# A graph layer's edge sort: one-hots and code products of several columns in one two-tensor VectorE instruction, without ScalarE

### What does this kernel compute?

```python
h = layernorm(x)
h_self = h @ W_self.T + b_self
H_all = einsum('rod,nd->rno', W_rel, h) + b_rel[:, None, :]      # 16 relations
agg = segment_sum(H_all[rel, tails], heads, 2500) + segment_sum(H_all[rel + 8, heads], tails, 2500)
x = x + relu(h_self + agg)
y = layernorm(x)
k = sum(y[:, 0:1] > [-1.5, -1, -.5, 0, .5, 1, 1.5], axis=-1)      # bin 0..7 of each row
x = x + y @ W_ffn[k]                                              # each row with the matrix of its bin
```

### What does the change do?

The codes and the one-hots become fp16 tiles in which the 3 to 5 columns of a step are the innermost index. Two `tensor_tensor` comparisons make all row and all column one-hots of a step from a new iota tile that repeats each number five times, and two `tensor_tensor` products replace ScalarE's multiplications. TensorE then reads every fifth, fourth or third element (a stride of 10, 8 or 6 bytes), for the weights and for the moving side. The number of elements, matmuls and steps stays.

```diff
-        code_hi0, code_lo0 = sb("code_hi0", [P, ECP], F32), sb("code_lo0", [P, ECP], F32)
+        code_hi0, code_lo0 = sb("code_hi0", [P, ECP], F16), sb("code_lo0", [P, ECP], F16)
...
-        ohc = sb("ohc", [P, SLOTS, WIN], F16)
-        ohr = sb("ohr", [P, SLOTS, 2, P], F16)
+        ohc = sb("ohc", [P, 2, WIN * COLS], F16)
+        ohr = sb("ohr", [P, 2, 2, P * COLS], F16)
+        iota_c = sb("iota_c", [P, WIN, COLS], F16)
...
+        def by_column(tile, n, m):
+
+            return tile[:, 0:n * m].rearrange("p (n c) -> p n c", c=m)
...
-            def multiply_codes(n, u, perm):
...
-                for v in range(cols[u]):
-                    s = (u % 2) * 5 + v
-                    f = perm_column(perm, n, u, v)
-                    nc.scalar.activation(ohr[:, s, 1, :], ohr[:, s, 0, :], ACT.Copy, scale=e_lo[d][:, bass.ds(f, 1)])
-                    last = nc.scalar.activation(ohr[:, s, 0, :], ohr[:, s, 0, :], ACT.Copy,
-                                                scale=e_hi[d][:, bass.ds(f, 1)])
-                last.then_inc(code_ready, 1)
...
             def permute(n, u, perm):
                 cols, win = perm[4:6]
                 pe.wait_ge(code_ready, perm_step(perm, n, u) + 1)
-                for v in range(cols[u]):
-                    s = (u % 2) * 5 + v
+                m = cols[u]
+                hot = by_column(ohc[:, u % 2, :], win, m)
+                for v in range(m):
                     for h in range(2):
-                        mm = nc.tensor.matmul(pm[h][:, 0:win], ohr[:, s, h, :], ohc[:, s, 0:win], start=False,
+                        coded = by_column(ohr[:, u % 2, 1 - h, :], P, m)
+                        mm = nc.tensor.matmul(pm[h][:, 0:win], coded[:, :, v], hot[:, :, v], start=False,
                                               stop=False, skip_group_check=True)
                 mm.then_inc(code_used, 1)
...
+            V.tensor_copy(iota_c[:, :, :], iota_i[:, :].rearrange("p (n a) -> p n a", a=1).broadcast_to([P, WIN, COLS]))
...
                 dve.wait_ge(code_used, perm_step(perm, n, u) - back + 3)
-                for v in range(cols[u]):
-                    s = (u % 2) * 5 + v
-                    f = perm_column(perm, n, u, v)
-                    V.tensor_scalar(ohr[:, s, 0, :], iota_h[:, 0:P], e_row[d][:, bass.ds(f, 1)], None, ALU.is_equal)
-                    last = V.tensor_scalar(ohc[:, s, 0:win], iota_h[:, 0:win], e_col[d][:, bass.ds(f, 1)], None,
-                                           ALU.is_equal)
-                last.then_inc(hot_ready, 1)
+                m, f = cols[u], perm_column(perm, n, u, 0)
+
+                def across(codes, k):
+                    return codes[:, bass.ds(f, m)].rearrange("p (a c) -> p a c", a=1).broadcast_to([P, k, m])
+
+                hot = by_column(ohr[:, u % 2, 0, :], P, m)
+                V.tensor_tensor(hot, iota_c[:, 0:P, 0:m], across(e_row[d], P), ALU.is_equal).then_inc(codes_of, 1)
+                V.tensor_tensor(by_column(ohc[:, u % 2, :], win, m), iota_c[:, 0:win, 0:m], across(e_col[d], win),
+                                ALU.is_equal)
+                dve.wait_ge(codes_of, perm_step(perm, n, u) + 1)
+                dve.nop(nofuse=True)
+                V.tensor_tensor(by_column(ohr[:, u % 2, 1, :], P, m), hot, across(e_hi[d], P), ALU.mult)
+                V.tensor_tensor(hot, hot, across(e_lo[d], P),
+                                ALU.mult).then_inc(code_ready, 1)
```

More of the change, by code:

```diff
@@ L53 @@
          (1, 300, 75, 18, (5, 5, 5, 4), 364)]
-SLOTS = 10
+COLS = 5
 SELF_ITS = NT // 2
@@ L135, in build @@
         bias = sb("bias", [P, 2, D], F32)
-        code_hi0, code_lo0 = sb("code_hi0", [P, ECP], F32), sb("code_lo0", [P, ECP], F32)
+        code_hi0, code_lo0 = sb("code_hi0", [P, ECP], F16), sb("code_lo0", [P, ECP], F16)
         c1 = 28672
-        e_hi = [code_hi0[:, :], big[:, c1:c1 + 2 * ECP].bitcast(F32)]
-        e_lo = [code_lo0[:, :], big[:, c1 + 2 * ECP:c1 + 4 * ECP].bitcast(F32)]
+        e_hi = [code_hi0[:, :], big[:, c1:c1 + ECP]]
+        e_lo = [code_lo0[:, :], big[:, c1 + 2 * ECP:c1 + 3 * ECP]]
         e_row = [big[:, c:c + ECP] for c in (32768, c1 + 4 * ECP)]
@@ L182, in build @@
         fbin = sb("fbin", [1, FT], I32)
-        ohrf = ohr[:, :, :, :].rearrange("p s h n -> p (s h n)").bitcast(F32)
+        ohrf = ohc[:, :, :].rearrange("p s n -> p (s n)").bitcast(F32)
         fsa = ohrf[:, 0:4 * P].rearrange("p (s n) -> p s n", s=4)
         fsc = ohrf[:, 4 * P:4 * (P + FT)].rearrange("p (s n) -> p s n", s=4)
+        def by_column(tile, n, m):
+            return tile[:, 0:n * m].rearrange("p (n c) -> p n c", c=m)
         bank = [ctx.enter_context(nc.psum_tensor(f"bank{i}", [P, D], F32)) for i in range(8)]
@@ L223, in build @@
         rank = sem("rank")
-        hot_ready = sem("hot_ready")
+        codes_of = sem("codes_of")
         code_ready = sem("code_ready")
@@ L485, in row_high @@
                                      scale=2.0 ** -14).then_inc(proj_hi, 1)
-            def multiply_codes(n, u, perm):
-                d, cols = perm[0], perm[4]
-                act.wait_ge(hot_ready, perm_step(perm, n, u) + 1)
-                act.nop(nofuse=True)
-                for v in range(cols[u]):
-                    s = (u % 2) * 5 + v
-                    f = perm_column(perm, n, u, v)
-                    nc.scalar.activation(ohr[:, s, 1, :], ohr[:, s, 0, :], ACT.Copy, scale=e_lo[d][:, bass.ds(f, 1)])
-                    last = nc.scalar.activation(ohr[:, s, 0, :], ohr[:, s, 0, :], ACT.Copy,
-                                                scale=e_hi[d][:, bass.ds(f, 1)])
-                last.then_inc(code_ready, 1)
             def iteration(w, nxt, q, perm, chunk):
@@ L505, in iteration @@
                         w_high(nxt, 4 * (w + 1) + q, q)
-                    if perm and u < len(perm[4]):
-                        multiply_codes(ITS * (w - 1) + q, u, perm)
                     if chunk or u < 2:
@@ L533, in _ @@
                 for u in range(STEPS):
-                    multiply_codes(PERMS[3][2] + i, u, PERMS[3])
                     if u % 2 == 0:
                         put_bias(SELF, 2 * i + u // 2 + 2, u // 2)
-            with act.Fori(PERMS[3][2] + SELF_ITS - 1, PERMS[3][2] + PERMS[3][3]) as n:
-                for u in range(STEPS):
-                    multiply_codes(n, u, PERMS[3])
             for u in range(4):
```

### What did one profiled run look like?

How to read it: one execution, slowest core, us unless ns; L and a number is a source line. 1 busy time by engine, 2 the same in 40 slices (tenths; PEclk the granted TensorE clock), 3 DMA queues, 4 the chain that set the end, 5 groups by cost and what they waited for, 6 DMA issues and landing times.

```text
span 2901.2 us, 57108 instructions
## 1 busy us (share of the span) xinstructions
PE 2313.6 (80%) x10466; PEld 1002.8 (35%) x10467; DVE 1927.6 (66%) x5937; ACT 1333.3 (46%) x3423; POOL 1476.3 (51%) x1644
## 2 busy tenths in 40 slices
PE   2699998998999998888888988887766666677267
PEld 1344444443444444444444444333221111110043
DVE  8686456798777777777767778877764444444731
ACT  4567776676555555455545556554430000000232
POOL 0000000001677777666666657777777777777244
PEclk9999999999999999999999999998985656655579
DMA  8322222223777877797777776666668767667744
GB/s 280 116 94 88 89 89 80 79 88 106 225 249 239 247 246 240 225 221 240 228 213 232 243 181 187 195 205 200 195 190 210 216 207 216 207 195 186 211 166 151
DMA packets 225819, 541.98 MB, mean 187 GB/s; under 512 B 31813, under 2 KB 64581, under 8 KB 225730
## 3 DMA queue, kind: packets, MB, share of 16 engines
q0 software_dynamic: 118592, 387.95, 46.9%
q1 hardware_dynamic: 107138, 153.09, 15.1%
HBM read 441.41 MB, written 101.71 MB: 187 GB/s over the span
## 4 chain that ended last, share of the span: by engine, by line
PE 33%; POOL 21%; issue 18%; DVE 14%; DVEq 6%; DMA 5%; ACT 3%; POOLq 0%; ACTq 0%; SPq 0%
POOL gath L383 19%; PE bank L664 7%; PE bank L652 5%; PE bank L654 5%; PE bank L653 5%; PE bank L690 4%; PE bank L692 4%; DVEq L1042 3%; DVE ohc L1028 3%; DVE ohr L1027 2%; DMA gath<-table,gidr 2%; DVE work L899 2%; DMA gath<-ffn_rows,fgi 1%; ACT trow L484 1%; DVE oh L1036 1%
## 5 line engine op out<-in xcount | busy, mean ns | idle before, releaser
L383 POOL DMA_INDIRECT gath<-table,gidr x1404 | 1353.9, 964 | 505.1 <-issue 380.1
L690 PE MATMUL bank<-gath,oh 128*128 128x512 f16 x1404 | 609.3, 434 | 369.8 <-DMA gath<-table,gidr 253.6
L1046 DVE SCALAR_TENSOR_TENSOR acc<-bank,ex,acc 128x512 f32 x702 | 526.9, 751 | 503.8 <-PE bank L692 400.7
L692 PE MATMUL bank<-gath,oh 128*128 128x512 f16 x1404 | 617.9, 440 | 0.0
L652 PE MATMUL bank<-big 128*128 128x512 f16 x1360 | 519.7, 382 | 8.5 <-ACT bank L472 7.8
L653 PE MATMUL bank<-big 128*128 128x512 f16 x1360 | 519.1, 382 | 0.0
L654 PE MATMUL bank<-big 128*128 128x512 f16 x1360 | 518.3, 381 | 0.0
L664 PE MATMUL bank<-ohc,ohr 128*128 128x388 f16 (+3 forms) x2544 | 444.4, 320 | 32.3 <-ACT ohr L496 32.3
L690 PEld LDWEIGHTS bank<-gath,oh 128*128 128x128 f16 x1404 | 139.8, 100 | 858.5 <-DMA gath<-table,gidr 361.8
L484 ACT ACTIVATE trow<-bank 128x512 f16<-128x512 f32 x320 | 189.9, 593 | 510.7 <-PE bank L654 510.5
L1028 DVE TENSOR_SCALAR ohc<-iota_h,big 128x388 f16<-128x388 f16 (+3 forms) x1272 | 418.2, 330 | 0.0
(11 more groups left out here) (182 smaller groups left out, 1505.1 us busy)
## 6 DMA issues: line engine op xcount, KB each, us to landing
table<-trow SPq DMA_DIRECT2D x320, 256.0 KB, 2.3
gath<-table,gidr POOLq DMA_INDIRECT x1404, 3.8
big<-in_L_gnn_W_rel SPq DMA_DIRECT2D x16, 1024.0 KB, 5.5
wstage<-in_L_gnn_W_rel SPq DMA_DIRECT2D x60, 256.0 KB, 3.8
big<-in_L_ffn_W SPq DMA_DIRECT2D x8, 1024.0 KB, 5.6
ffn_rows<-acc SPq DMA_DIRECT2D x20, 256.0 KB, 2.1
ffn_rows<-trow SPq DMA_DIRECT2D x20, 256.0 KB, 2.0
gath<-in_x SPq DMA_DIRECT2D x19, 256.0 KB, 2.9
```

Of the source, the lines that this page charges most:

```text
L383: pool.indirect_dma_start(out=gath[:, v * 2 * D:(v + 1) * 2 * D], out_offset=None, in_=table[d].ap(), in_offset=bass.IndirectOffsetOnAxis( ...
L690: nc.tensor.matmul(ps, oh[:, v, :], gath[:, v * 2 * D:v * 2 * D + D], start=(v % GT == 0), stop=False)
L692: nc.tensor.matmul(ps, oh[:, v, :], gath[:, v * 2 * D + D:(v + 1) * 2 * D], start=False, stop=(v % GT == GT - 1)).then_inc(agg, 1)
L1046: V.scalar_tensor_tensor(out=tile, in0=ag[v // GT % 3][:, :], scalar=agg_scale, in1=tile, op0=ALU.mult, op1=ALU.add).then_inc(agg_read, 1)
```

### What were the times without the change?

| | |
|---|---|
| time, median of 3 | 2910.42 us |
| span of the profiled execution | 2901.2 us |
| TensorE matmul busy | 2313.6 us (80%) |
| VectorE busy | 1927.6 us (66%) |
| ScalarE busy | 1333.3 us (46%), of it 988 us the code products (L495, L496) |
| GpSimd busy | 1476.3 us (51%), of it 1353.9 us issuing 1404 gathers |
| VectorE: row one-hots L1027, column one-hots L1028, 1272 of each | 319.6 us, 418.2 us |
| TensorE: permutation matmuls L664 | 2544, mean 320 ns, 444.4 us |
| the idle before them that ended with ScalarE | 32.3 us |
| 260 to 480 us (no ranking, no sums): waits of L664 for ScalarE | 13.9 us |
| 620 to 700 us (ranking): busy of TensorE, VectorE, ScalarE | 74.71, 73.05, 59.11 of 80 us |
| 1765 to 2150 us: waits of the sums' matmuls for gathered rows | 74.4 us |

### What happened to the run time?

Change in run time: +12.5%.

The kernel takes 3270.89 us (3270.58 to 3272.41, 3 runs) where it took 2910.42 us: 360 us slower, and above the range of 2900 to 3040 us. The ratio over the fast runs is 1.1251, 95% interval 1.1233 to 1.1268; the two medians alone give 1.124, and the spans of the two profiled executions, 2901.2 and 3268.8 us, lie 367.6 us apart.

The account below looks back on a forecast made before the run. TensorE sets the permutation's pace, held up by VectorE from 700 us, with gathers setting it from 1765 us: 2910 + 45 + 20 - 12 = 2963 us, between 2900 and 3040, chance of slower 0.82.

Parts of the forecast that it names:

- the sum: Whole kernel: 2910 us before, plus 45 and 20 for longer VectorE steps, minus 12 of ScalarE waits, gives 2963 us.
- TensorE's matmuls stay as they are: Permutation, about 165 to 2155 us: unstated assumption that the matmuls keep their old time; no term for them.
- strided reads could slow TensorE: Permutation matmuls: named only as a possibility on the slow side, without a size or a chance of its own.
- Longer VectorE steps set back the one-hots of the sums by 0.5 us a step, 45 us in all: 700 to 1765 us: five-column step 2.4 against 1.91 us; +40 us on 81 waiting steps, +45 with some new waits.
- Where VectorE also ranks edges its longer steps cost 20 us, and the waits for ScalarE's products that vanish give back 12: Ranking: VectorE full, 15 iterations of three steps add about 20 us; about 12 of 32.3 us ScalarE waits come back.
- From 1765 us on the gathers set the pace and hide the rest: Last part of the permutation, from 1765 us: gathers set the pace, so longer VectorE steps there add nothing.
- nearly all off the path: 700 to 1765 us: TensorE waited 4.4 us for ScalarE's products, so removing their 988 us saves little.

### Why was the prediction wrong?

The main cause of the 360 us is TensorE reading the moving side of the permutation's matmuls, the column one-hots, with a step of 6, 8 or 10 bytes. With VectorE's work kept and only TensorE's reads put back to a step of one element the kernel took 2983.6 us; with the weights alone strided 2981.7 us; with the moving side alone strided 3262.0 us, against 2903.7 us for the kernel before beside them. The matmuls' mean time went from 320 to 521 ns with the change and back to 323 ns without strides. The direction, slower, came out as forecast, but mostly for a reason that the sum did not hold: what the prediction put into its sum, longer VectorE steps, is left over without the strides as 80 us where the sum had 53, and more than half of these 80 us lie in a stretch where the sum had nothing.

**TensorE's matmuls stay as they are (not said, but in the sum).** This is the step that failed. The prediction took the 2544 matmuls over at their old price and named "strided reads could slow TensorE" only as a possibility without a number. It was worth some 280 us (3262.0 against 2983.6 us), nearly four fifths of the loss. The rows of the kernel before show the permutation's matmuls only unstrided, so the price could not be read off; but by the prediction's own account TensorE set the pace from 165 to 1765 us, with the permutation's matmuls 444 us of its work over the kernel, and a term that doubles such a piece deserved a price and a chance of its own. The Trainium skill (SBUF — State Buffer, the note on SBUF cachelines in the section "Door 1: The DMA port swizzle") gives 8 bf16 elements as the stride that is free. For fp16, which is as wide, this trace does not agree on TensorE's moving side: at 3 elements a matmul of 388 columns follows the one before after 0.26 us, at 4 elements after 0.345 us, and unstrided after 0.164.

**Longer VectorE steps set back the one-hots of the sums by 0.5 us a step, 45 us in all.** The mechanism was right and the size nearly so. Elements go at 0.50 ns each ((1289 - 959) / (1820 - 1164), for 16-bit two-tensor instructions of 1820 and 1164 elements), where the prediction took 0.52. The Trainium skill (VectorE: DVE Perf Modes, the perf-mode tier table) has two elements a cycle, and the trace agrees, for rows of three and five elements too. A step of five columns takes 2.53 us instead of 2.4, against 1.91 before. With TensorE's reads unstrided its waits for these one-hots grew from 97.4 us to 137.1 us, and the second and third block of the sorting (706 to 1732 us in the kernel before) took 36 us longer.

**Where VectorE also ranks edges its longer steps cost 20 us, and the waits for ScalarE's products that vanish give back 12.** With unstrided reads the first block of the sorting (up to 706 us in the kernel before) took 11 us longer, where the two terms make 8. The give-back was taken again elsewhere: over the kernel the permutation's waits fell from 32.3 to 4.9 us, but in this block TensorE's waits for the bias that ScalarE puts into the bank of a projection rose from 2.7 to 34.3 us. ScalarE does that after VectorE has read the low half of the row before, and its own waits for VectorE there rose from 48.2 to 245.8 us.

**From 1765 us on the gathers set the pace and hide the rest.** Wrong, and in an instructive way. The gathers do set the pace there, so whatever slows them is not hidden: two-tensor instructions of VectorE held up GpSimd, and the fourth block of the sorting (1732 to 2156 us in the kernel before) took 45.5 us longer with unstrided reads. Its 310 gathers were busy 344.3 instead of 298.3 us, 46 us more. With the longest of the four instructions replaced by one-tensor ones at about equal VectorE time the block got 25 us shorter. The Trainium skill (SBUF — State Buffer, "Who interferes with whom") says that a VectorE instruction with two SBUF inputs contends with a GpSimd instruction that reads SBUF; the trace agrees, as all 68 gathers over 1.05 us in that block ran beside one and had begun after it. It also infers that descriptor generation is not held up by a tensor_tensor; these gathers, which read their indices from SBUF, were.

**Where the rest of TensorE's extra time stayed.** The permutation's matmuls are busy 484 us longer than before and 476 us longer than in the unstrided kernel, and some 280 us of that showed in the time. In the second and third block of the sorting most of it did (94.5 and 124.4 us between the unstrided kernel and the kernel after, of 109.5 and 138.8). In the fourth the matmuls grew by 139.5 us and the block by 8.8, since TensorE had been waiting for gathered rows there: 102.9 us of such waits in the unstrided kernel, 10.4 us in the kernel after. In the first block 49.4 of 88.6 us showed; 30 of the other 39 us took the place of TensorE's waits for the bias, which fell from 34.3 to 4.1 us.

ScalarE's products (a sum of 988 us over four groups, 803 us counted once) were nearly all off the path, as predicted: all waits of the permutation's matmuls for them were 32.3 us, and no run with the products gone was faster than the kernel before. No run takes them away without lengthening VectorE's steps.

### What carries over to other kernels?

Interleaving operands so that VectorE does several columns in one instruction moves the stride to whoever reads them: keep TensorE's moving operand at a step of one or two fp16 elements and put the stride on the weights, whose load hides under the matmul before. Before taking work off an engine, ask which engine the stage waits for; here 734 us less of ScalarE could save 32.3 us of waits at most, while of 476 us more of TensorE's matmuls some 280 were paid. Where GpSimd issues gathers back to back, long two-tensor VectorE instructions cost gather time even if VectorE has room (46 us in a block of 424).

### What did the hardware show that was not expected?

- TensorE's moving operand in fp16, time from one matmul to the next per column: 0.42 ns at a step of 2 bytes (0.164 us / 388), 0.44 at 4 (0.150 / 338), 0.67 at 6 (0.259 / 388), 0.89 at 8 (0.345 / 388), 1.11 at 10 (0.376 / 338). From 4 bytes on that is 9.0 bytes passed over per ns and partition, whatever the step. Steps above 10 bytes were not tried.
- The 128 strided weights of a load cost 15 to 17 ns more (116 against 99 to 101 ns) at steps of 6 to 10 bytes, and nothing in time.
- A gather's issue on GpSimd, 0.95 us alone, took up to 3.24 us beside two-tensor instructions of VectorE that followed each other without a gap, and then ended about when the last of them did, or later. All 68 gathers held in the fourth block had begun after such an instruction; of 66 that ran beside one and kept their length 50 had begun before it. Five one-tensor instructions of 364 elements in between cut the excess over 0.95 us in that block from 49.0 to 21.0 us. The same one-hots in the kernel before, ten short one-tensor instructions a step, cost 2.3 us.
